# Feed-forward's end in a decoder layer: which engine copies the four result banks, and when

## The chip, the cores and the metric

The kernel runs on one core of a Trainium2 chip. The metric is the device time of one execution in microseconds (us): 850.92 us before the change, the median of 3 runs (850.11 to 852.31). A core has several engines, each with an instruction stream of its own that it works through in order: TensorE (PE: matmuls and transposes; PEld: its weight loads), VectorE (DVE), ScalarE (ACT) and GpSimd (POOL); SyncE (SP) issues the DMAs here. Engines wait for each other by semaphores: an instruction raises one when it has ended, another engine's instruction waits for a value. TensorE writes its results into PSUM, eight banks of 128 partitions x 512 fp32; ScalarE and VectorE read them there.

## The reference, cut to what matters

The reference is one decoder layer on x of 2 batches x 512 tokens x 256: windowed self-attention, cross-attention, then a feed-forward with 32 routed experts and a shared one. Only the last concerns the change:

```
def expert_step(acc, inp):
    gu, dn, c = inp
    g = xf @ gu[:I].T
    u = xf @ gu[I:].T
    o = jax.nn.silu(g) * u @ dn.T
    return (acc + c[:, None] * o, None)
routed, _ = jax.lax.scan(expert_step, jnp.zeros_like(xf), (experts_gate_up, experts_down, combine.T))
sh = jax.nn.silu(xf @ shared_gate_w.T) * (xf @ shared_up_w.T)
shared_out = sh @ shared_down_w.T
return (routed + shared_out).reshape(b, s, h)
...
x = x + _L0_ffn_ref(_layernorm(x, axis=-1), ...)
```

## The kernel before, in words

The feed-forward works feature by token: TensorE multiplies weights by nT, the normalised input turned so that features lie on partitions. There are 34 experts (2 halves of the shared one and 32 routed), and each is worked for two batches c of 512 tokens, so there are 68 steps n. A step has a gate product (bank 4 or 5), an up product (bank 7) and a down product. fp32 operands are split in a high and a low part, so a product is three matmuls for each part of its sum. The four result banks 0 to 3 (YF_BANK) gather the down products of all experts: banks 0 and 1 hold the two halves of the 256 features for batch 0, banks 2 and 3 for batch 1. A step with c = 0 writes banks 0 and 1 alone, one with c = 1 banks 2 and 3.

In each step ScalarE makes the silu of the gate (silu, L970), VectorE weighs it (weigh_gate, L1382) and multiplies it by the up product (multiply, L1397), ScalarE rounds the result to its high part (high_h, L974), VectorE subtracts to get the low part (low_h, L1401), and TensorE's down (L1915) takes high parts first and then waits for the low one. The last matmul of down raises the semaphore d_ps, so it stands at 67 after the last step of batch 0 and at 68 after the last of all. GpSimd splits the weights ahead of this, SyncE loads them.

Behind the loop comes the end. ScalarE waits for d_ps 68 and copies banks 0 and 1 to the tile yT in SBUF (L1011); VectorE waits for the same value and copies banks 2 and 3 (L1462). TensorE turns yT back to tokens on partitions, 16 transposes of 128x128, four for each r of 0 to 3, into bank 4 + r (L1982); r 0 and 1 are batch 0 and wait for ScalarE's copies (yT_a), r 2 and 3 are batch 1 and wait for VectorE's (yT_d). VectorE adds the residual x_sb to each bank and writes y_out (L1465), and SyncE stores it with one DMA of 256 KB for each r (L468). The order of everything here is written out by hand: each engine's stream runs in the order of its code.

Of the kernel before, what the change touches and what calls it, by code (L numbers as in the profile page):

```python
# [7 lines left out]
ACT = mybir.ActivationFunctionType  # L8
# [44 lines left out]
EXPERTS = NE + SHARED  # L53
# [5 lines left out]
def mk_decoder(nc, ins, out):  # L59
    ctx = ExitStack()  # L60
    stage_a = ExitStack()
    with ctx:
# [3 lines left out]
        def sem(name):  # L66
            return ctx.enter_context(nc.semaphore(name))

        banks = ctx.enter_context(nc.psum_tensor("banks", [P, 8, 512], F32))
# [114 lines left out]
        def sf(name, shape, dt):  # L184
            return sb(name, shape, dt, stage_f)
# [30 lines left out]
        yT = sf("yT", [P, 4, 512], F32)  # L216
# [4 lines left out]
        YF_BANK, G_BANK, C_BANK, U_BANK = 0, 4, 6, 7  # L221
# [82 lines left out]
        d_ps = sem("d_ps")  # L304
# [2 lines left out]
        hid_ok = sem("hid_ok")  # L307
        hh_ok = sem("hh_ok")
        hlo_ok = sem("hlo_ok")
        yT_a = sem("yT_a")  # L310
        yT_d = sem("yT_d")
        yN_ps = sem("yN_ps")
        y_fin = sem("y_fin")

# [367 lines left out]
        def _(act):  # L682
# [285 lines left out]
            def silu(n, c):  # L968
                act.wait_ge(g_ps, n + 1)
                act.activation(sg[:, c], banks[:, G_BANK + c], ACT.Silu).then_inc(sg_ok, 1)  # L970
# [34 lines left out]
            for m in range(4):  # L1005
                high_h(last_n + m, m % 2)
                if m < 3:
                    silu(last_n + m + 1, (m + 1) % 2)
            act.wait_ge(d_ps, 2 * EXPERTS)
            for r in range(2):  # L1010
                act.activation(yT[:, r], banks[:, YF_BANK + r], ACT.Copy).then_inc(yT_a, 1)  # L1011

        @block.vector
        def _(dve):
# [388 lines left out]
            def hidden(n, c):  # L1403
                multiply(n, c)
                low_h(n, c)
# [50 lines left out]
            with dve.Fori(2, EXPERTS // 2) as i:  # L1456
                for m in range(4):
                    weigh_gate(i * 4 + m, m % 2, i, m // 2)
                    hidden(i * 4 + m, m % 2)
            dve.wait_ge(d_ps, 2 * EXPERTS)  # L1460
            for r in range(2, 4):
                dve.tensor_copy(yT[:, r], banks[:, YF_BANK + r]).then_inc(yT_d, 1)  # L1462
            for r in range(NT // 2):
                dve.wait_ge(yN_ps, r + 1)
                dve.tensor_tensor(y_out[:, 2 * r:2 * r + 2].rearrange("p t c -> p (t c)"), banks[:, 4 + r],  # L1465
# [3 lines left out]
        def _(pe):  # L1469
# [505 lines left out]
            for r in range(NT // 2):  # L1975
                c = r // 2
                if r % 2 == 0:
                    pe.wait_ge(yT_a if c == 0 else yT_d, 2)
                for tt in range(2):
                    for f in range(KC):  # L1980
                        tok = ((2 * r + tt) * P) % 512
                        mm = pe.transpose(banks[:, 4 + r, tt * C + f * P:tt * C + (f + 1) * P],  # L1982
                                          yT[:, 2 * c + f, tok:tok + P], ident[:])
                mm.then_inc(yN_ps, 1)
# [70 lines left out]
```

## Time and profile before

| what | value |
|---|---|
| runs | 850.11, 852.31, 850.92 us; median 850.92 |
| profiled execution | 851.44 us, of which the span, first to last instruction, is 849.6 |
| busy share of the span | PE 95%, DVE 65%, POOL 56%, ACT 45% |
| mean granted TensorE clock | 0.981 of full speed |

The page's times are from the profiled execution alone. A row of the timeline gives the start in us, the duration in us, the engine, the line and the operation with what it writes and reads; in brackets stands how long the engine was idle before it and what it waited for. SPq is SyncE's DMA queue.

### The profile page before, as it was taken

How to read it: one execution, taken by the hardware profiler on the slowest of the kernel's cores; microseconds unless marked ns; L12 is line 12 of the kernel's file. 1: busy time of each engine (PE TensorE's matmuls, PEld its weight loads, DVE VectorE, ACT ScalarE, POOL GpSimd, SP SyncE). 2: the span in 40 equal slices, each digit the busy share in tenths (PEclk: the TensorE clock that was granted, in tenths of full speed). 3: DMA queues.
4: the chain of work that ended last, by engine and by line, in shares of the span. 5: the costliest groups of instructions: out<-in, count | busy, mean ns of one | idle time of the engine just before them, and what ended most of it. 6: DMA issues, size and time to landing. Idle time of an engine off the chain costs nothing.

```text
span 849.6 us, 14563 instructions
## 1 busy us (share of the span) xinstructions
PE 807.3 (95%) x4912; PEld 538.7 (63%) x4912; DVE 550.8 (65%) x908; ACT 381.5 (45%) x610; POOL 477.7 (56%) x377
## 2 busy tenths in 40 slices
PE   4989897699999999999999999999999999999997
PEld 3746565455555555555555546868888888888885
DVE  5538676767666666667677748975555555555554
ACT  3867565145555455544555456442222332223322
POOL 5244222278888888888888885323434444443430
PEclk9989998799999999999999999999999999999999
DMA  5640002000101010101000001104332332323231
GB/s 193 190 121 27 27 27 74 12 1 25 42 25 40 25 40 25 40 25 40 25 25 25 16 10 41 38 0 137 100 117 107 109 117 99 128 88 130 92 106 50
DMA packets 34722, 54.28 MB, mean 64 GB/s; under 512 B 3776, under 2 KB 22976, under 8 KB 34560
## 3 DMA queue, kind: packets, MB, share of 16 engines
q1 hardware_dynamic: 34688, 53.83, 19.6%
q8 instruction: 21, 0.34, 0.2%
q14 instruction: 13, 0.11, 0.0%
HBM read 44.25 MB, written 9.57 MB: 63 GB/s over the span
## 4 chain that ended last, share of the span: by engine, by line
PE 86%; DVE 7%; ACT 2%; POOL 2%; issue 1%; DMA 1%; DVEq 0%; ACTq 0%; SPq 0%; POOLq 0%
PE banks L1694 14%; PE banks L1991 12%; PE banks L1675 11%; PE banks L1915 10%; PE banks L1992 10%; PE banks L1993 10%; PE banks L1646 5%; PE banks L1683 3%; PE banks L1558 3%; PE banks L1703 2%; DVE nmx L1230 1%; PE banks L1660 1%; PE banks L1531 1%; POOL hl L534 1%; DVE on_l L1304 1%
## 5 line engine op out<-in xcount | busy, mean ns | idle before, releaser
L595 POOL TENSOR_TENSOR acc<-acc,pT 128x1024 f32<-128x1024 f32 x94 | 224.4, 2388 | 22.0 <-POOL acc L595 10.5
L1230 DVE TENSOR_REDUCE nmx<-banks 128x1 f32<-128x512 f32 x256 | 164.4, 686 | 99.4 <-PE banks L1646 99.4
L856 ACT ACTIVATE pT<-banks 128x1024 f32<-128x1024 f32 x128 | 124.8, 1025 | 70.8 <-PE banks L1683 70.8
L650 POOL CAST wf_h<-wf_raw 128x512 fp32r<-128x512 f32 x64 | 47.4, 741 | 167.7 <-PE banks L1915 106.0
L1694 PE MATMUL banks<-pT,v_f 128*64 128x512 f32 x512 | 126.3, 605 | 0.0
L1993 PE MATMUL banks<-nT_h,wf_l 128*128 128x512 f32 x272 | 107.1, 394 | 0.0
L1992 PE MATMUL banks<-nT_l,wf_h 128*128 128x512 f32 x272 | 107.0, 393 | 0.0
L1991 PE MATMUL banks<-nT_h,wf_h 128*128 128x512 f32 x272 | 106.3, 391 | 0.0
L1401 DVE TENSOR_TENSOR hid_l<-hid,hid_h 128x512 fp32r<-128x512 f32 x68 | 66.1, 972 | 45.7 <-ACT hid_h L974 45.7
L974 ACT ACTIVATE hid_h<-hid 128x512 fp32r<-128x512 f32 x68 | 43.1, 634 | 107.2 <-DVE hid L1397 100.7
L1382 DVE TENSOR_TENSOR gc<-c_bc,sg 128x512 f32<-128x512 f32 x62 | 43.2, 697 | 60.0 <-ACT sg L970 60.0
L970 ACT ACTIVATE sg<-banks 128x512 f32<-128x512 f32 x68 | 40.7, 599 | 85.1 <-PE banks L1993 85.0
L657 POOL TENSOR_TENSOR wf_l<-wf_raw,wf_h 128x512 fp32r<-128x512 f32 x68 | 70.5, 1038 | 11.5 <-POOL wf_h L650 11.5
L1694 PEld LDWEIGHTS banks<-pT,v_f 128*64 128x64 f32 x512 | 31.1, 136 | 59.7 <-issue 50.0
L1646 PE MATMUL banks<-k_h,q_h 64*128 64x512 f32 x256 | 58.6, 456 | 5.1 <-DVE nmx L1230 4.4
L1244 DVE RECIPROCAL rsum<-rsum 128x128 f32<-128x128 f32 x64 | 57.7, 929 | 7.8 <-ACT rsum L868 7.8
L1991 PEld LDWEIGHTS banks<-nT_h,wf_h 128*128 128x128 f32 x272 | 51.1, 188 | 12.6 <-issue 0.2
L595 POOL TENSOR_TENSOR acc<-pT 128x1024 f32<-128x1024 f32 x16 | 38.0, 2375 | 37.5 <-ACT pT L856 20.2
L1992 PEld LDWEIGHTS banks<-nT_l,wf_h 128*128 128x128 f32 x272 | 51.0, 188 | 12.5
L1993 PEld LDWEIGHTS banks<-nT_h,wf_l 128*128 128x128 f32 x272 | 51.0, 188 | 11.0
L1915 PE MATMUL banks<-hid_h,wf_h 128*128 128x512 f32 x136 | 53.8, 396 | 0.1
L1915 PE MATMUL banks<-hid_h,wf_l 128*128 128x512 f32 x136 | 53.6, 394 | 0.0
(237 smaller groups left out, 1518.4 us busy)
## 6 DMA issues: line engine op xcount, KB each, us to landing
c_bc<-comb_dram SPq DMA_DIRECT2D x31, 512.0 KB, 3.9
wf_raw<-wf_dram SPq DMA_DIRECT2D x34, 384.0 KB, 4.3
v_dram<-v_st SPq DMA_DIRECT2D x32, 256.0 KB, 3.5
v_f<-v_dram SPq DMA_DIRECT2D x16, 512.0 KB, 3.3
wraw<-wx_dram SPq DMA_DIRECT2D x8, 320.0 KB, 3.6
x_sb<-x_dram SPq DMA_DIRECT2D x2, 512.0 KB, 4.0
ctxT<-ctxT_dram SPq DMA_DIRECT2D x1, 1024.0 KB, 8.5
out_dram<-y_out SPq DMA_DIRECT2D x4, 256.0 KB, 2.5
```

What stands on the lines that cost most here:

```text
L595: pool.tensor_tensor(dst, left, this, ALU.add).then_inc(add_ok, 1)
L657: pool.tensor_tensor(wf_l[:, j, cols], wf_raw[:, j, cols], wf_h[:, j, cols].bitcast(F32), ALU.subtract)\
L856: act.activation(pT[:, kb].rearrange("p h t -> p (h t)"), banks[:, r:r + 2].rearrange("p h t -> p (h t)"), ACT.Exp).then_inc(ex_ok, 1)
L1230: dve.tensor_reduce(nmx[:, s % QB, h, s // QB:s // QB + 1], banks[:, bank + h], AX.X, ALU.max, negate=True)\
L1401: dve.tensor_tensor(hid_l[:, c], hid[:, c], hid_h[:, c].bitcast(F32), ALU.subtract).then_inc(hlo_ok, 1)
L1646: pe.matmul(banks[:, bank + h], q_h[b][rows, qb * P:(qb + 1) * P], k_h[b][rows, c * 512:(c + 1) * 512], start=True, stop=True).then_inc(mx ...
L1675: pe.matmul(banks[:, S_BANK + 2 * (kb % 2) + h], k[b][rows, keys], q[b][rows, :], start=(n == 0), stop=False)
L1694: pe.matmul(banks[rows, O_BANK], v_f[b][:, kb, XD * h:XD * (h + 1)], pT[:, kb, h], start=(kb == 0), stop=(kb == KB - 1)).then_inc(pv_ps, 1)
L1915: return pe.matmul(banks[:, YF_BANK + 2 * c + f], w[:, j, at:at + P], hidden[:, buf], start=start, stop=False, skip_group_check=True)
L1991: pe.matmul(dst, ah, bh, start=(k == 0), stop=False)
L1992: pe.matmul(dst, ah, bl, start=False, stop=False)
L1993: mm = pe.matmul(dst, al, bh, start=False, stop=(k == n - 1))
```

## The change

ScalarE copies all four result banks. It copies banks 0 and 1 once d_ps is 67, which the last down product of batch 0 sets, and banks 2 and 3 once d_ps is 68. VectorE's copies are gone; its adds are the first thing that it does behind the loop. The two semaphores yT_a and yT_d become one, yT_ok; TensorE waits for 2 of it ahead of batch 0's transposes and for 4 ahead of batch 1's.

```
-            act.wait_ge(d_ps, 2 * EXPERTS)
-            for r in range(2):
-                act.activation(yT[:, r], banks[:, YF_BANK + r], ACT.Copy).then_inc(yT_a, 1)
+            for c in range(2):
+                act.wait_ge(d_ps, 2 * EXPERTS - 1 + c)
+                for r in range(2 * c, 2 * c + 2):
+                    act.activation(yT[:, r], banks[:, YF_BANK + r], ACT.Copy).then_inc(yT_ok, 1)
...
-            dve.wait_ge(d_ps, 2 * EXPERTS)
-            for r in range(2, 4):
-                dve.tensor_copy(yT[:, r], banks[:, YF_BANK + r]).then_inc(yT_d, 1)
             for r in range(NT // 2):
                 dve.wait_ge(yN_ps, r + 1)
...
                 if r % 2 == 0:
-                    pe.wait_ge(yT_a if c == 0 else yT_d, 2)
+                    pe.wait_ge(yT_ok, 2 * c + 2)
```

ScalarE's stream at its end, before the change, from the high part of the last step but one (the waits for semaphores are in brackets, without their values):

```order
L974 ACTIVATE hid_h<-hid 128x512 [waits hid_ok]
L970 ACTIVATE sg<-banks 128x512 [waits g_ps]
L974 ACTIVATE hid_h<-hid 128x512 [waits hid_ok]
L1011 ACTIVATE yT<-banks 128x512 [waits d_ps]
L1011 ACTIVATE yT<-banks 128x512
L62 UNCONDITIONAL_BRANCH
```

The same end of ScalarE's stream after the change, where the lines above L1011 have moved up by one:

```order
L973 ACTIVATE hid_h<-hid 128x512 [waits hid_ok]
L969 ACTIVATE sg<-banks 128x512 [waits g_ps]
L973 ACTIVATE hid_h<-hid 128x512 [waits hid_ok]
L1011 ACTIVATE yT<-banks 128x512 [waits d_ps]
L1011 ACTIVATE yT<-banks 128x512
L1011 ACTIVATE yT<-banks 128x512 [waits d_ps]
L1011 ACTIVATE yT<-banks 128x512
L62 UNCONDITIONAL_BRANCH
```

Two copies have become four, with a second wait between the pairs; nothing ahead of them has moved.

VectorE's stream from the loop's end on, as a difference of before (-) and after (+):

```order
 L1456 REGISTER_ALU
 L1456 COMPARE_AND_BRANCH
-L1462 COPY yT<-banks 128x512 [waits d_ps]
-L1462 COPY yT<-banks 128x512
-L1465 TENSOR_TENSOR y_out<-banks,x_sb 128x512 [waits yN_ps] x4
+L1462 TENSOR_TENSOR y_out<-banks,x_sb 128x512 [waits yN_ps] x4
 L62 UNCONDITIONAL_BRANCH
```

The two copies have left VectorE's stream and the four adds are as before. On TensorE the order stays; only the semaphore's name at the two waits is another.

## Rows read from the trace of the kernel before

**Rows 1.** The page, part 4: the chain that ended last, shares by engine

```profile
PE 86%; DVE 7%; ACT 2%; POOL 2%; issue 1%; DMA 1%; DVEq 0%; ACTq 0%; SPq 0%; POOLq 0%
```

**Rows 2.** The same chain in order of time, its end: start us, us, what

```profile
840.50 1.69 PE banks L1915 x6
...
842.21 0.60 ACT yT L1011
842.81 0.50 ACTq L62
843.31 0.04 issue
843.35 0.67 PE banks L1982 x4
...
844.04 1.89 DVE y_out L1465 x3
```

**Rows 3.** Timeline of the end: start us, us, engine, line, operation [idle before <-releaser]

```profile
839.76 0.64 PE L1915 MATMUL banks<-hid_l,wf_h 128*128 128x512 f32 x2
839.82 0.63 ACT L974 ACTIVATE hid_h<-hid 128x512 fp32r<-128x512 f32 x1 [1.55 <-DVE hid L1397]
840.48 0.69 DVE L1401 TENSOR_TENSOR hid_l<-hid,hid_h 128x512 fp32r<-128x512 f32 x1 [0.70 <-ACT hid_h L974]
841.55 0.63 PE L1915 MATMUL banks<-hid_l,wf_h 128*128 128x512 f32 x2
...
841.78 0.40 PE L1915 MATMUL banks<-hid_l,wf_h 128*128 128x512 f32 x1
842.21 1.08 ACT L1011 ACTIVATE yT<-banks 128x512 f32<-128x512 f32 x2 [1.76 <-PE banks L1915]
842.21 1.29 DVE L1462 COPY yT<-banks 128x512 f32<-128x512 f32 x2 [1.04 <-PE banks L1915]
...
843.35 1.97 PE L1982 MATMUL banks<-ident,yT 128*128 128x128 f32 x16 [1.17 <-ACT yT L1011]
844.04 2.48 DVE L1465 TENSOR_TENSOR y_out<-banks,x_sb 128x512 f32<-128x512 f32 x4 [0.54 <-PE banks L1982]
844.76 2.17 SPq L468 DMA_DIRECT2D out_dram<-y_out  x4
```

**Rows 4.** Line 468, issues min/median/max ns; then busy by stretch, last columns DMA share, GB/s

```profile
L468 SPq DMA_DIRECT2D out_dram<-y_out x4: 372/380/400, 844.8 to 846.6; - x4
...
DMA to landing us min/median/max: 2.2/2.5/2.7
...
845.60:845.80 0.20, 0.00 (x0) 0.00 (x0) 0.20 (x1) 0.00 (x0) 0.00 (x0) 1.00 0.47 159
...
847.20:848.00 0.80, 0.00 (x0) 0.00 (x0) 0.00 (x0) 0.00 (x0) 0.00 (x0) 1.00 1.03 339
848.60:848.80 0.20, 0.00 (x0) 0.00 (x0) 0.00 (x0) 0.00 (x0) 0.00 (x0) 0.50 0.83 277
```

**Rows 5.** Line 1011, duration ns min/median/max, first and last start us

```profile
L1011 ACT ACTIVATE yT<-banks x2: 591/594/597, 842.2 to 842.7; 128x512 f32<-128x512 f32 x2
```

**Rows 6.** Timeline of TensorE at two earlier places with transposes (L1836)

```profile
552.59 0.39 PE L1993 MATMUL banks<-nT_h,wf_l 128*128 128x512 f32 x1
552.82 1.03 PE L1836 MATMUL banks<-ident,xn 128*128 128x128 f32 x8
...
544.77 0.60 PE L1836 MATMUL banks<-ident,xn 128*128 128x128 f32 x4
```

**Rows 7.** Busy PE, PEld, DVE, ACT, POOL in one stretch; timeline of VectorE and GpSimd

```profile
837.66:838.26 0.60, 0.60 (x4) 0.48 (x3) 0.00 (x0) 0.60 (x1) 0.00 (x0) 1.00 0.00 0
...
823.29 1.30 POOL L657 TENSOR_TENSOR wf_l<-wf_raw,wf_h 128x512 fp32r<-128x512 f32 x1 [0.18 <-POOL wf_h L650]
...
823.81 1.32 DVE L1401 TENSOR_TENSOR hid_l<-hid,hid_h 128x512 fp32r<-128x512 f32 x1 [0.70 <-ACT hid_h L974]
```

**Rows 8.** DMA queues in the stretch 841 to 842: packets, MB, share of 16 engines

```profile
q14 instruction: 1, 0.01, 3.3%
```

More of the change, by code:

```diff
@@ L309, in mk_decoder @@
         hlo_ok = sem("hlo_ok")
-        yT_a = sem("yT_a")
-        yT_d = sem("yT_d")
+        yT_ok = sem("yT_ok")
         yN_ps = sem("yN_ps")
```

## The prediction

> **What bounds the kernel now.** I read the page's chain first [rows 1]: TensorE carries 86% of it. The change, though, lies behind the expert loop, so only the end of the span counts for it. The chain in order of time [rows 2] shows that end. The last down product runs to 842.19, ScalarE copies two banks to 843.31, the first four transposes take 0.67 us, then VectorE's adds stand one after another from 844.04. The timeline [rows 3] shows what the chain leaves out. VectorE's two copies run beside ScalarE's two, from the same 842.21, and TensorE stands idle from 842.18 to 843.35. The 16 transposes take 1.97 us, the four adds 2.48 us, and the first of four output DMAs is issued at 844.76.
>
> The stretch behind the adds needs its own look [rows 4]. The four DMAs are issued 0.61 us apart (844.76, and the last at 846.6), their data starts moving at about 845.65, and the queue is then full (share 1.03) until about 848.8. That is 3.1 us for four pieces, 0.78 each. The time from issue to landing grows from 2.2 to 2.7, as it must where pieces come each 0.61 us and take 0.78: 3 x 0.17 = 0.5. So the outputs leave at the queue's pace, and the last landing (844.76 + 2.2 + 3 x 0.78 = 849.30) follows from the **first** issue. A step that makes only the last add earlier would not show in full; one that makes the first add earlier does.
>
> **Removed and added.** VectorE loses two copies, 1.29 together; ScalarE gets two more of 0.59, which overlap to 1.08 a pair [rows 3, 5]. VectorE's copies were hidden beside ScalarE's and the transposes of the first batch; alone they are worth nothing. What matters is where the new ScalarE pair stands.
>
> **First batch's copies.** Banks 0 and 1 get their last write from the next-to-last down product, whose two closing matmuls start at 839.76 and end at 840.40 [rows 3]. In its queue ScalarE is busy with the last hid_h until 840.45. So the wait for the next-to-last product is met when ScalarE arrives, and the copies run from 840.48 to 841.56. Nothing that the product needs is queued behind them: the last hid_h is done, and behind them stands only the second pair, which cannot start before 842.21. They are hidden by the last down product (840.50 to 842.18); without that cover they would cost their 1.08.
>
> **TensorE.** Its wait for the first pair (ready at 841.56) is met 0.46 before the last product's final matmul, which starts at 841.78. Transposes that follow matmuls with nothing to wait for start one pitch of 0.23 behind the last of them: 552.59 and 552.82 [rows 6]. So they start at 842.02 in place of 843.35. The first four take 0.60 in such a place, 0.67 behind the idle stretch [rows 2, 6]. All eight of the first batch take 1.03 and end at 843.05.
>
> **Second batch.** Its copies begin when the last product ends, as the first pair does now: 842.21 to 843.29, and its transposes at 843.35, where today's first ones stand. Today's VectorE pair is through at 843.50, but behind today's first eight transposes it holds nothing up. That bank's add needs four transposes, 844.04.
>
> **Adds.** First: 842.02 + 0.60 + 0.02 = 842.64, against 844.04, so 1.40 earlier. Second: one pitch of 0.61 later, 843.25 to 843.94. Third: 844.04. Fourth: 844.65 to 845.34, against 846.52, so 1.18 earlier.
>
> **Outputs.** Issues at 843.36, 843.97, 844.76 and 845.37. With 0.9 us to the first byte the four could start moving at 844.26, 844.87, 845.66 and 846.27. The queue's pace puts them at 844.26, 845.04, 845.82 and 846.60. The third comes 0.16 and the fourth 0.33 before the queue needs it, so the queue stays full and the last landing moves by the first add's 1.40.
>
> **Sum.** The profiled execution took 851.44 us, 849.6 of it span and 1.84 around it. Less 1.40 that is 850.04. It stands 0.52 above the median of the runs, 850.92, by which I forecast: 849.5.
>
> **Costs that no row shows.** ScalarE reading two banks while TensorE writes two others and VectorE makes hid_l. The near rows are ScalarE's silu from one bank while TensorE fills another: 0.60, with TensorE's pitch at 0.23 and TensorE busy all through [rows 7]. Beside a VectorE copy out of the same banks' memory it is 0.59 [rows 3, 5]. The far row is a stretch that this kernel does show: hid_l takes 1.32 instead of 0.69 beside GpSimd's subtraction [rows 7]. If the copies stretched hid_l like that, it would end at 841.80 instead of 841.17. The products that wait for it would start 0.25 late (841.55 is their start), and 1.15 would be left. If ScalarE's copies themselves took 1.9 times as long (2.05 a pair), the first pair would end at 842.53 and the second at 844.58. Then the transposes stand at 842.55 and 844.62, the last add ends at 846.6 as now, and its DMA, with an empty queue ahead of it, lands at about 848.8: 0.5 would be left. I take 0.59, since that row has ScalarE and VectorE on the very banks in question; a gain from faster copies is excluded because the cover ends later anyway.
>
> **Rivals.**
> *The end follows the last issue.* If each output took a fixed time from its own issue, whatever stands ahead of it, the last add would count: 1.18 to 1.19, 849.7. For it: all four landings lie within 0.3 of the median 2.5. Against it: the full queue and the growth from 2.2 to 2.7 [rows 4]. In the Trainium skill, "DMA: Bandwidth & Descriptors", section "Latency and other measured facts", says that the receipt from the target memory, not the moving of data, makes most of a DMA's fixed cost of about 2 us. By that rule this rival would hold, and the rows above show both parts: 2.2 us for the first piece, and a queue behind it.
>
> *The change does not do what it says.* If the first pair starts only with the last product's end, ScalarE copies four banks in a row, 842.21 to about 844.27 (0.59 and three pitches of 0.49). The first transposes stand at 843.35 as now, the second eight at 844.66 behind them as now, and the time stays 850.9. For it: ScalarE reaches the wait only 0.05 behind the product's end. Against it: reaching it late costs nothing until 0.46 us are used up.
>
> *Slower: ScalarE's second pair is late.* That pair, two on VectorE before, is now the third and fourth copy in one engine's stream, at the very end of a program that has grown by two instructions just there. The place where this could bite is code loading: an instruction packet moves inside the last microseconds, between 841 and 842 [rows 8]. If ScalarE had to wait for its last two, I price it by the shortest transfer that I see, 2.2 us [rows 4]: the pair ends at 845.49, the third add starts at 846.22, the fourth ends at 847.5. Its DMA then meets an empty queue and lands at 849.74 instead of 849.30, so 851.4. It decides from a delay of 1.7 us on (a last issue after 847.1). Against it: today's end shows no wait for code, although its packet moves at the same place; the chain's "issue" piece between copy and transposes is 0.04 [rows 2].
>
> **How the numbers follow.** Forecast 0.62, end by the last issue 0.18, no change or only part of the gain 0.12, late second pair 0.05. That leaves 0.03 for a gain beyond the first add's 1.40, which no row offers. The range holds the first three cases and some scatter: the runs lie 0.81 below and 1.39 above their median, and a median scatters less. So 849.5 less 1.1 is 848.4, and no change (850.9) plus 0.5 is 851.4. What a measurement of this kernel can tell from no change is about 0.3%, 2.55 us. The forecast is 0.16%, so it counts as no change. Faster by more would need 1.15 us beyond the sum: 0.06. Slower by more would need a second pair late by over 4.2 us: 0.02. Within: 0.92.
>
> **What would show each step.** In the profile after: four ScalarE copies, the first two between 840.4 and 841.7 relative to today's clock and the other two right behind the last down matmul. No idle stretch of TensorE between that matmul and the first transposes, and one of about 0.3 before the second eight. Adds at about 842.6, 843.25, 844.04 and 844.65, so two and two with a small gap. The first DMA issue 1.4 and the last 1.2 earlier, landings growing from 2.2 to about 2.5, and a span near 848.2. Wrong would be: a wait of TensorE for ScalarE ahead of the first transposes, hid_l longer than 0.7 at the end, a DMA share below 1 between the first and the last output, or a span above 849.

## The result and the profile after

The changed kernel takes 849.52 us, the median of 15 runs, beside 850.98 for the kernel before in 15 runs. The ratio is 0.9982 with a 95% interval of 0.9974 to 0.9990. That is a gain of 1.5 us, 0.9 to 2.2 by the interval, small but not nothing. The profiled execution took 849.93 us with a span of 848.1; before it was 851.44 with 849.6.

The end of the timeline after the change answers to [rows 3]: start us, us, engine, line, operation, and in brackets the idle time before it.

```profile
839.74 0.63 ACT L973 ACTIVATE hid_h<-hid 128x512 fp32r<-128x512 f32 x1 [1.55 <-DVE hid L1397]
840.36 1.08 ACT L1011 ACTIVATE yT<-banks 128x512 f32<-128x512 f32 x2
842.12 1.08 ACT L1011 ACTIVATE yT<-banks 128x512 f32<-128x512 f32 x2 [0.67 <-PE banks L1912]
...
840.40 0.69 DVE L1401 TENSOR_TENSOR hid_l<-hid,hid_h 128x512 fp32r<-128x512 f32 x1 [0.70 <-ACT hid_h L973]
842.56 2.68 DVE L1462 TENSOR_TENSOR y_out<-banks,x_sb 128x512 f32<-128x512 f32 x4 [1.46 <-PE banks L1979]
...
841.45 0.63 PE L1912 MATMUL banks<-hid_l,wf_h 128*128 128x512 f32 x2
841.92 1.03 PE L1979 MATMUL banks<-ident,yT 128*128 128x128 f32 x8
843.26 1.09 PE L1979 MATMUL banks<-ident,yT 128*128 128x128 f32 x8 [0.30 <-ACT yT L1011]
...
843.27 2.37 SPq L467 DMA_DIRECT2D out_dram<-y_out  x4
```

ScalarE's first pair now runs beside the last down product, whose closing two matmuls start at 841.45. The first eight transposes follow those matmuls with no idle time ahead of them, where 1.17 stood before. The second eight wait 0.30 for ScalarE. The first add has moved from 844.04 to 842.56, and the first output DMA from 844.76 to 843.27.

The outputs answer to [rows 4]: first line 467 with its issues, then stretches with the busy time of PE, PEld, DVE, ACT and POOL, the granted clock, the DMA share and GB/s.

```profile
L467 SPq DMA_DIRECT2D out_dram<-y_out x4: 372/380/400, 843.3 to 845.3; - x4
...
DMA to landing us min/median/max: 2.2/2.4/2.5
...
844.00:844.20 0.20, 0.20 (x4) 0.11 (x2) 0.20 (x1) 0.00 (x0) 0.00 (x0) 1.00 0.05 15
844.20:844.40 0.20, 0.15 (x2) 0.00 (x0) 0.20 (x1) 0.00 (x0) 0.00 (x0) 1.00 0.89 302
844.40:845.20 0.80, 0.00 (x0) 0.00 (x0) 0.80 (x2) 0.00 (x0) 0.00 (x0) 1.00 1.02 337
846.00:846.80 0.80, 0.00 (x0) 0.00 (x0) 0.00 (x0) 0.00 (x0) 0.00 (x0) 1.00 1.04 350
847.20:847.40 0.20, 0.00 (x0) 0.00 (x0) 0.00 (x0) 0.00 (x0) 0.00 (x0) 1.00 0.51 164
```

The data move from about 844.2 to 847.3 with the queue full, 3.1 us as before.

What lies ahead of the end is never at exactly the same time in two profiles (last section). So profiles are compared here from one common point, the start of the last down product's two closing matmuls: 841.55 before, 841.45 after. From there to the end of the span it is 8.05 before and 6.65 after. Spans are given to 0.1, so such a distance holds to about 0.05 and the difference of two to about 0.1.

### The profile page after: what moved, and what is told of

It reads as the page before. It is cut to its first block, busy times and chain, and to the rows that moved or that the text cites. A ratio compares the mean times of both kernels' runs of the same rounds, so it can differ in the third digit from the quotient of the medians.

```text
span 848.1 us, 14563 instructions
## 1 busy us (share of the span) xinstructions
PE 807.0 (95%) x4912; PEld 538.7 (64%) x4912; DVE 550.0 (65%) x906; ACT 382.3 (45%) x612; POOL 476.2 (56%) x377
## 4 chain that ended last, share of the span: by engine, by line
PE 86%; DVE 7%; ACT 2%; POOL 2%; issue 1%; DMA 1%; DVEq 0%; ACTq 0%; SPq 0%; POOLq 0%
PE banks L1691 14%; PE banks L1988 12%; PE banks L1672 11%; PE banks L1912 10%; PE banks L1989 10%; PE banks L1990 10%; PE banks L1643 5%; PE banks L1680 3%; PE banks L1555 3%; PE banks L1700 2%; DVE nmx L1230 1%; PE banks L1657 1%; POOL hl L533 1%; PE banks L1528 1%; DVE on_l L1304 1%
```

## The experiments

Theory: the gain is that the first batch's copies start early, hidden by the last down product; it reaches the end whole because the outputs leave at the queue's pace, so the first issue sets the end. Rivals: the gain comes from freeing VectorE of its copies; the last issue sets the end. Each edit is shown against the changed kernel and cut to the lines that matter. This table holds what came out, in us; the last three columns are distances from the common point in the profile (those of the last issue to about 0.05).

| kernel | median, runs | ratio to before | first issue | last issue | end of span |
|---|---|---|---|---|---|
| before | 850.98, 15 | | 3.21 | 5.0 | 8.05 |
| the change | 849.52, 15 | 0.9982 (0.9974 to 0.9990) | 1.82 | 3.8 | 6.65 |
| the change, again | 849.37, 11 | 0.9986 (0.9977 to 0.9995) | 1.81 | 3.8 | 6.71 |
| all four wait (e1_together) | 850.98, 11 | 1.0001 (0.9992 to 1.0010) | 3.22 | 5.0 | 8.15 |
| second pair on VectorE (e2_vec_second) | 850.27, 11 | 0.9991 (0.9982 to 1.0000) | 2.58 | 4.4 | 7.46 |
| first output held (e3_first_held) | 850.20, 11 | 0.9988 (0.9979 to 0.9997) | 2.41 | 3.9 | 7.31 |
| second pair split (e4_split) | 849.19, 11 | 0.9980 (0.9971 to 0.9989) | 1.97 | 3.8 | 6.85 |
| batch by batch (e5_reorder) | 848.79, 12 | 0.9984 (0.9975 to 0.9992) | 0.20 | 3.5 | 6.22 |
| first output in halves (e6_halves) | 849.12, 11 | 0.9985 (0.9976 to 0.9993) | 1.33 | 3.8 | 6.50 |

The first two kernels were timed beside each other, the four from e1 to e4 beside runs of before with a median of 850.91, and the other three beside 850.77. The second profile of the changed kernel was expected to give 6.65 once more and gave 6.71. In the first seven rows the end lies 4.83 to 4.93 behind the first issue, but 2.9 to 3.4 behind the last: the end keeps its distance from the first issue.

**The engine without the early start.** ScalarE copies all four, behind one wait.

```
-            for c in range(2):
-                act.wait_ge(d_ps, 2 * EXPERTS - 1 + c)
-                for r in range(2 * c, 2 * c + 2):
-                    act.activation(yT[:, r], banks[:, YF_BANK + r], ACT.Copy).then_inc(yT_ok, 1)
+            act.wait_ge(d_ps, 2 * EXPERTS)
+            for r in range(4):
+                act.activation(yT[:, r], banks[:, YF_BANK + r], ACT.Copy).then_inc(yT_ok, 1)
```

> ScalarE copies all four banks, VectorE none, as in the changed kernel, but all four wait for the last down product. Theory (the gain is the early start of the first pair): the copies end at about 844.2 on the changed kernel's clock, the first transposes stand at 843.26, the second eight right behind them at 844.3, the adds at 843.95 and then every 0.61. First DMA issue 844.67 instead of 843.27, span 849.5, no gain over the kernel before (850.9, ratio 1.000). Rival (the gain is that VectorE is rid of its copies and its adds need not queue behind them): span 848.1, ratio 0.998.

The time is that of the kernel before, ratio 1.0001. Its timeline:

```profile
840.95 0.63 PE L1911 MATMUL banks<-hid_l,wf_h 128*128 128x512 f32 x2
841.62 2.06 ACT L1010 ACTIVATE yT<-banks 128x512 f32<-128x512 f32 x4 [1.76 <-PE banks L1911]
842.76 2.07 PE L1978 MATMUL banks<-ident,yT 128*128 128x128 f32 x16 [1.18 <-ACT yT L1010]
843.45 2.48 DVE L1461 TENSOR_TENSOR y_out<-banks,x_sb 128x512 f32<-128x512 f32 x4 [2.87 <-PE banks L1978]
844.17 2.17 SPq L467 DMA_DIRECT2D out_dram<-y_out  x4
```

VectorE idles 2.87 ahead of its adds, rid of its copies, and nothing comes of it. TensorE waits 1.18 again, as before the change. Four copies in a row on one engine cost the outputs nothing here either: the 16 transposes take 2.07 where they took 1.97, but the four adds stand one behind another for 2.48 as before. The engine move alone is worth nothing.

**The early start with VectorE's copies left in place.** ScalarE copies banks 0 and 1 behind d_ps 67, VectorE keeps banks 2 and 3.

```
+            dve.wait_ge(d_ps, 2 * EXPERTS)
+            for r in range(2, 4):
+                dve.tensor_copy(yT[:, r], banks[:, YF_BANK + r]).then_inc(yT_d, 1)
             for r in range(NT // 2):
                 dve.wait_ge(yN_ps, r + 1)
```

> ScalarE copies the first pair early, VectorE keeps the second pair, in front of its adds. Theory: the transposes of the first batch stand at 841.9 as in the changed kernel, but the first add waits behind VectorE's copies, 842.12 to 843.41, so it stands at 843.43 instead of 842.56. Issues 844.14, 844.75, 845.35, 845.96; the end follows the first issue, 0.87 later than in the changed kernel: span 849.0, ratio 0.9993. Rival (the early start is all, who copies the second pair does not matter): span 848.1, ratio 0.998.

```profile
840.84 0.62 PE L1915 MATMUL banks<-hid_l,wf_h 128*128 128x512 f32 x2
841.30 1.03 PE L1982 MATMUL banks<-ident,yT 128*128 128x128 f32 x8
...
841.50 1.29 DVE L1462 COPY yT<-banks 128x512 f32<-128x512 f32 x2 [1.03 <-PE banks L1915]
842.71 2.47 DVE L1465 TENSOR_TENSOR y_out<-banks,x_sb 128x512 f32<-128x512 f32 x4
843.42 2.16 SPq L468 DMA_DIRECT2D out_dram<-y_out  x4
```

The transposes of the first batch are as early as in the changed kernel, 0.46 behind the common point, but the first add has to wait behind VectorE's two copies. The end is at 7.46, about 0.6 better than before and 0.8 worse than the change, much as the first issue is (0.63 and 0.76). So the early start needs VectorE free; alone it gives somewhat under half of the 1.4. By time alone this gain is not told from none, since its interval ends at 1.0000. The expectation put the first add 0.1 too late: it starts 0.08 ahead of the end of the copies.

**First issue or last issue.** The changed kernel, with the first output held until the second add is done.

```
-                sp.wait_ge(y_fin, r + 1)
+                sp.wait_ge(y_fin, max(r + 1, 2))
```

> The changed kernel, with the first output DMA held until the second add is done, so it is issued at 843.87 instead of 843.27 and the second one 0.38 behind it; the third and fourth issues stay at 844.67 and 845.26. Theory (the outputs leave at the queue's pace, the end follows the first issue): the span grows by 0.6 to 848.7. Rival (the end follows the last issue): span 848.1, unchanged.

```profile
842.19 0.62 PE L1912 MATMUL banks<-hid_l,wf_h 128*128 128x512 f32 x2
843.29 2.68 DVE L1462 TENSOR_TENSOR y_out<-banks,x_sb 128x512 f32<-128x512 f32 x4 [1.47 <-PE banks L1979]
844.60 2.01 SPq L467 DMA_DIRECT2D out_dram<-y_out  x4
...
DMA to landing us min/median/max: 2.2/2.7/3.0
```

The adds stand where they stood, the first issue is 0.59 later and the last only 0.1, and the end is 0.6 to 0.7 later. The longest landing has grown from 2.5 to 3.0: the pieces wait in the queue. With the raw span the answer would be wrong, since this profile's common point lies 0.74 later than that of the changed kernel; the distance from the common point is what counts. The last-issue rival falls.

**The second pair on two engines.**

```
+            act.wait_ge(d_ps, 2 * EXPERTS)
+            act.activation(yT[:, 2], banks[:, YF_BANK + 2], ACT.Copy).then_inc(yT_ok, 1)
...
+            dve.wait_ge(d_ps, 2 * EXPERTS)
+            dve.tensor_copy(yT[:, 3], banks[:, YF_BANK + 3]).then_inc(yT_d, 1)
```

> The changed kernel, with the second pair split: ScalarE copies bank 2, VectorE bank 3, both from 842.12. Theory: the pair ends at 842.81 instead of 843.20, but VectorE's first add moves behind its copy, 842.83 instead of 842.56. The second eight transposes follow the first eight without a gap at 842.95. Issues 843.54, 844.14, 844.75, 845.35: the first 0.27 later, the last 0.09 later. End by the first issue: span 848.4. Rival, end by the last issue: 848.2. A rival that the second pair's copies hold the end: span 847.7.

```profile
840.45 0.62 PE L1916 MATMUL banks<-hid_l,wf_h 128*128 128x512 f32 x2
840.91 2.10 PE L1985 MATMUL banks<-ident,yT 128*128 128x128 f32 x16
...
841.11 0.69 DVE L1463 COPY yT<-banks 128x512 f32<-128x512 f32 x1 [1.03 <-PE banks L1916]
841.72 2.47 DVE L1466 TENSOR_TENSOR y_out<-banks,x_sb 128x512 f32<-128x512 f32 x4
```

TensorE's gap ahead of the second eight is gone, and still the end is about 0.2 later, as the first add is by 0.16 (1.27 behind the common point instead of 1.11). So removing TensorE's 0.30 wait from the changed kernel wins nothing, and the rival by which the second pair's copies hold the end falls. The size was expected as 0.27 by the first issue, again with the copy counted 0.1 too long. The median, 849.19, is no worse than that of the change: the time doesn't tell 0.2 us, the profile does.

**How far the first issue goes.** The first output in two halves, each with its own transposes, add and DMA; the second half is turned into bank 0.

```
+            for t in range(2):
+                dve.wait_ge(yN_ps, t + 1)
+                dve.tensor_tensor(y_out[:, t], banks[:, 4 if t == 0 else 0, t * C:(t + 1) * C], x_sb[:, t],
+                                  ALU.add).then_inc(y_fin, 1)
```

> The changed kernel, with the first output in two halves: two adds of 128x256 and two DMAs of 128 KB; the second half's transposes go to bank 0, which is free by then. Issues on the changed kernel's clock: 842.76, 843.14, 843.72, 844.67, 845.26, so the first is 0.5 earlier and the last three are where they are or 0.15 earlier. Theory (the queue's pace counts only while the queue is full, and it now runs empty for 0.2 twice): the end comes 0.2 earlier, 6.45 from the start of the last two matmuls. Rival (the end follows the first issue whatever comes behind): 0.5 earlier, 6.15. Rival (the last issue): unchanged, 6.65.

```profile
841.20 0.62 PE L1916 MATMUL banks<-hid_l,wf_h 128*128 128x512 f32 x2
842.07 0.76 DVE L1462 TENSOR_TENSOR y_out<-banks,x_sb 128x256 f32<-128x256 f32 x2 [1.25 <-PE banks L1983]
842.53 2.85 SPq L467 DMA_DIRECT2D out_dram<-y_out  x5
...
844.20:844.40 0.20, 0.00 (x0) 0.00 (x0) 0.20 (x2) 0.00 (x0) 0.00 (x0) 1.00 0.59 164
844.60:845.20 0.60, 0.00 (x0) 0.00 (x0) 0.38 (x1) 0.00 (x0) 0.00 (x0) 1.00 0.99 323
845.20:845.40 0.20, 0.00 (x0) 0.00 (x0) 0.00 (x0) 0.00 (x0) 0.00 (x0) 1.00 0.36 108
```

The first issue is 0.49 earlier, the end only 0.15 to 0.2. The first and the last of the three stretches show why: the DMA share falls to 0.59 and to 0.36 on either side of a full one (0.99), so the queue waits for later pieces. The first issue sets the end only as long as the queue does not run empty. What was won is about the 0.16 by which the prediction had the third output ready before the queue needs it. That output, the fourth here, is issued 3.2 behind the common point in both kernels, so it may be what sets the end now; this is a reading of the numbers and was not tested by itself.

**Batch by batch.** A version built on this: the last two experts are worked in the order batch 0, batch 0, batch 1, batch 1, so the first batch's banks are complete one step earlier.

```
+            def last(m):
+                return 2 * EXPERTS - 4 + m, m % 2, m // 2, EXPERTS - 2 + m % 2
...
+            for m in range(4):
+                if m < 3:
+                    gate(*last(m + 1))
+                    up(*last(m + 1))
+                else:
+                    pe.wait_ge(yT_ok, 2)
+                    turn_back(0)
+                down(*last(m))
```

> A further version. The last two experts are worked batch by batch instead of expert by expert, so that batch 0 has its last down product one step (4.2) earlier; ScalarE copies its two banks in its gap there, TensorE turns the first four blocks back in its 0.45 gap before the last down product, VectorE's first add stands behind the last hid_l. Behind the last product ScalarE copies bank 2 and VectorE bank 3. On the changed kernel's clock: issues 841.8, 843.54, 844.15, 844.76, so the first piece is gone before the others queue, the next three leave at the queue's pace from 844.46. Theory: data ends 0.53 earlier, 6.1 from the start of the last two matmuls to the end, 850.9 less 1.9 in time. Rival (first issue decides always): 5.2. Rival (the transposes ahead of the last product delay it): the last product starts later behind hid_h than 0.04, and 6.1 holds but nothing is won in time.

```profile
838.90 0.63 ACT L974 ACTIVATE hid_h<-hid 128x512 fp32r<-128x512 f32 x1 [1.55 <-DVE hid L1401]
839.32 0.60 PE L1984 MATMUL banks<-ident,yT 128*128 128x128 f32 x4
839.67 0.48 PE L1922 MATMUL banks<-hid_h,wf_h 128*128 128x512 f32 x1
840.68 0.62 PE L1922 MATMUL banks<-hid_l,wf_h 128*128 128x512 f32 x2
...
840.88 0.40 SPq L468 DMA_DIRECT2D out_dram<-y_out  x1
842.85 1.29 DVE L1472 TENSOR_TENSOR y_out<-banks,x_sb 128x512 f32<-128x512 f32 x2 [0.22 <-PE banks L1984]
844.17 0.37 SPq L468 DMA_DIRECT2D out_dram<-y_out  x1
...
844.40:844.60 0.20, 0.00 (x0) 0.00 (x0) 0.00 (x0) 0.00 (x0) 0.00 (x0) 1.00 0.55 179
```

The end comes 6.22 behind the common point, 0.49 better than the changed kernel beside it. The four transposes ahead of the last down product make it start 0.14 behind the end of hid_h (838.90 + 0.63) instead of 0.05, so 0.4 of that is left. That is the delay that the last rival named, past its 0.04. The end is also 0.1 later than the 6.1 expected: the third add waits 0.22 for its transposes, and the DMA share falls to 0.55 ahead of the third output's data (last row), so the queue is not full there. The rival by which the first issue always decides (5.2) falls. The median, 848.79, is the lowest of all kernels here, and the version is faster than before by its interval. It can't be told from the change by time: their intervals, 0.9975 to 0.9992 and 0.9977 to 0.9995, lie over each other.

## Why the prediction came out

The forecast was 849.5 and the measurement 849.52. That the two lie only 0.02 apart is luck, since the interval of the gain runs from 0.9 to 2.2 us. So is the span of 848.1 where one near 848.2 was forecast: the second profile of the changed kernel has 847.3. The terms of the sum are not luck, as the profile shows. Counted from the common point, predicted and measured:

- The first pair starts 1.07 before it, and the measurement shows 1.09; the pair takes 1.08 in both. Neither hid_l (0.69) nor the last product was stretched by it, so the low bound of the unknown cost was the true one.
- The first eight transposes start 0.47 behind it in both and take 1.03. The second eight start at 1.80, measured 1.81.
- The first add stands at 1.09, measured 1.11; the first issue at 1.81, measured 1.82, and the last at 3.82, measured 3.8.
- Landings grow from 2.2 to 2.5 in both, and the end moves by 1.40 in both.

Of the rivals, the end by the last issue was close in time (849.7). The profile of the change leans against it, with 1.40 at the end where the last issue moved by 1.2, and the held first output decides. Its price was not wrong so much as unfit to decide by: 0.2 us lies inside the interval of any time here. The rival in which the change does not do what it says did not come about; the kernel with one wait is that rival built, and its 850.98 beside 850.91 for the kernel before bears out the price of 850.9. ScalarE's late second pair did not come about either: it starts 0.67 behind the common point and takes 1.08 like the first.

Not all of it held. The prediction said that about 0.3% is what a measurement can tell from no change. With 15 runs on each side the interval is 0.08% wide to each side, and the 0.17% to 0.18% found is clear of no change, though below the 0.3% by which the chances were given. It said that what matters is where the new ScalarE pair stands, and that VectorE's copies alone are worth nothing. The second is so; the first is half of it, for with VectorE's copies left in place about 0.8 of the 1.4 is lost.

Two readings were wrong without touching the sum. The first pair, ready at 841.56, is 0.22 ahead of the last product's final matmul at 841.78; the 0.46 runs to the transposes at 842.02. And the rival with one wait put the second eight transposes at 844.66, though copies that end at 844.27 let them start soon after. The price stood: in the kernel with one wait the four adds take 2.48, as before the change.

The prediction let the first issue set the end on the condition that the queue stays full, and had 0.16 to spare for it. The output in halves, 0.49 earlier at the front and 0.15 to 0.2 at the end, shows what happens beyond it.

How much of an output's time goes by ahead of the moving of its data and how much behind it is seen where one runs alone. In the batch-by-batch version the first piece does, and its time splits:

```profile
841.60:841.80 0.20, 0.14 (x2) 0.00 (x0) 0.20 (x1) 0.20 (x1) 0.00 (x0) 1.00 0.01 5
841.80:842.00 0.20, 0.00 (x0) 0.00 (x0) 0.20 (x2) 0.14 (x1) 0.00 (x0) 1.00 0.89 302
842.40:842.60 0.20, 0.20 (x4) 0.20 (x3) 0.20 (x1) 0.00 (x0) 0.00 (x0) 1.00 0.87 297
842.60:842.80 0.20, 0.20 (x4) 0.20 (x3) 0.03 (x1) 0.00 (x0) 0.00 (x0) 1.00 0.08 21
...
DMA to landing us min/median/max: 2.2/2.2/2.3
```

Issued at 840.88, it moves data from 841.8 to 842.6 and lands at about 843.1: 0.9 to the first byte, 0.8 of moving, about 0.5 behind the last byte. So the larger part of the 1.4 that are not moving lies ahead of the first byte. The Trainium skill, "DMA: Bandwidth & Descriptors", section "Latency and other measured facts", has the receipt as the dominant part of the fixed cost. This trace differs, 0.5 behind the last byte against 0.9 ahead of the first, and the measurement decides for this queue.

## What to carry to other kernels

At a kernel's end, ask which transfer's issue decides. As long as every next piece is issued before the queue has moved those ahead of it (0.78 each here, with issues 0.6 and 0.8 apart), it is the first, and what delays the first piece counts whole. Look for work that waits for a later product than its own data needs, and for an engine that is idle one product earlier. Try the parts of such a change one by one: here the move to the other engine was worth nothing alone, the earlier start under half, and both together 1.4 us. An effect of 1 us in 850 is read from distances to a common point in the profile, not from spans.

## What was not expected of the hardware

The scatter between the nine profiles is made in their first 200 us. These are the rows of ScalarE's copies of the cross-attention's outputs (line, operation, ns min/median/max, first and last start us) in the kernel before, and in the changed kernel's second profile:

```profile
L861 ACT ACTIVATE o_all<-banks x16: 597/599/602, 195.6 to 519.6; 128x512 f32 x12, 128x512 f32<-128x512 f32 x4
```

```profile
L860 ACT ACTIVATE o_all<-banks x16: 598/599/602, 194.7 to 518.7; 128x512 f32 x12, 128x512 f32<-128x512 f32 x4
```

The first of these copies starts at 195.6 and at 194.7. In the nine profiles it starts between 194.5 (the split pair) and 196.3 (the held first output), 1.8 apart. From there to the common point near 841 the nine take 645.85 to 645.95, so the whole of the 646 us repeats within 0.1 (the starts are read to 0.1). What differs in the first 195 us was not looked into; it stays open.

VectorE starts an add before the copy ahead of it has ended by the profile: 842.71, where the copies run from 841.50 for 1.29, so 0.08 early. Counting durations instead of the pitch of 0.61 made two expectations 0.1 too late.
